# A decoder layer on eight cores: the step order of all five engines rewritten

### Which function is being tuned?

```python
x = x + self_attention(layernorm(x))        # causal, 16 heads of 16, rotary, keys and values from a latent of 64
x = x + cross_attention(layernorm(x), ctx)  # 16 heads of 16, biases b1..b4
x = x + moe(layernorm(x))                   # shared gate/up/down (256) + 8 experts of 128, top 2 by router
# x, ctx: (128, 128, 256) f32; all weights f32
```

### Which lines change?

The step strings of all five engines are replaced. No step other than warm steps is added or taken away, and none moves to another engine; only the order in which each engine takes the chains changes. Warm steps on TensorE go from 33 to 42. Two things are derived from the TensorE string and follow it: which user of a PSUM bank comes before which. The strings were written by a scheduler that was given other prices for transfers and for conflicts at a port.

```diff
     SYNC: (
-        "SWIWWKWIKIIWWKKIWWIIWWKSIWXIIISIXKKFIISIXKFKIFISIXKFKIFISIXKFKFISIXKFFSXKFFXFFGFG"),
+        "WWWKISKWWIIWWKIIWIKWWIWSXIISIKIXIFSKIXIKIFFKSKIXIFIIFKXKKFSIKIFISIXKFFXKSFFXFFGFG"),
     POOL: (
-        "ZZIZZKIIIKIIIIIITSTISTISTSIKIXTIIXTSSTISITSIIIIXXTIITSITSTFSKSFFIIIFFXXTFFFFFTFIIFIFTFSFFFSFFTSFKSFI"
+        "ZZIKZIIIKZIIIIIISTTIITSTSSIKIXIIXTTSSTSTISIIIIXIITSTTITFSISSFIIXFKIXFFFFXFFFTIFFITFTFFIFFFTFSSSFSFII"
...
     SCALAR: (
-        "WWWZIKWWWIKWIKWIIIKIWITSWTKSTIISTSWWTSITSWIWTSXTISXTSIITSWTSICDTCDIDSCDIDCCTDIITSXCTXSTKTSFKTFSDFSCD"
+        "WWWKIWWZKWWKIIWIKWIIIITSTSWTISWTISTSIWTKSITWSXTISWXTSTSWIITTICDSDCDISCDIDCDCTIITSXCTXSTKTSFDSFFKTSCD"
...
     VECTOR: (
-        "IWWWIIWIWIWIKWIKIIWIIKIKITISTWISITSWTSIWIWTSITSISTTXISXTISXTISWIXSTWIWICDTIDCTIDCSIDSTICSXITXDISDTCD"
+        "WWIWIIWWIIKWWKIIIIIWWIKIIISTKITSITSWTISIWTSIWSTISTTXISXTISXTWISXTISIWCDTIWICTDIDSCIDSITCSXIDTXIDSTCI"
...
     TENSOR: (
-        "MMMMMMMMMMMMMMMIMMIMMIKMMIKIMMKIMMMMMIMMIKIMMTSTTISSTITSSITTSSTSMTSTISTSISTTISTTSSXTITSSXITTSSISTTSC"
-        "DTICDDCTICDDCSIDCDSCTDSIDCTDCITDSCTIDTSCXTSTXTSCTSKTSFTSDKFTSDFCDFSCDSFCDISFFCDSCDICDFIFFCTTCFDCDTFF"
-        "DFFFDITFFFITSCFFFITFFXFTSXSFFFFFFTSCKSTCFDFSDTSKDFTSDICTFSCDFCFDICDFSCFFSDCIFSFFCTTCFDCDTFFDFFFDITFF"
...
+        "MMMMMMMMMMMMMMMMMIMMIKIMMMKMMMIMMMMIKIMMMMMMMMIMMMIMMIKSTISTTSITSTSITTSSTSTSTISTSISTTTITSSSXTTISXSTT"
+        "SITSSTICDTSTICDCDIDDCSICDDSTCCDSIDCDTCDITSCTIDTSXTCSTXTSCTSKTSFTSDKFSDFFDCTSCDSFCDFSFICDSCFDIFCDIFTC"
+        "TDCTDFFCIDFSTFFFDFFFTCITFFFISFXCFTFXTSFFFSFFFTKSDCFFSDTSKDTFSIDCTFFSCDFCDICDFSCFFISFDSCFFCTITCFDCDTF"
...
```

More of the change, by code:

```diff
@@ L198 @@
     SYNC: (
-        "SWIWWKWIKIIWWKKIWWIIWWKSIWXIIISIXKKFIISIXKFKIFISIXKFKIFISIXKFKFISIXKFFSXKFFXFFGFG"),
+        "WWWKISKWWIIWWKIIWIKWWIWSXIISIKIXIFSKIXIKIFFKSKIXIFIIFKXKKFSIKIFISIXKFFXKSFFXFFGFG"),
     POOL: (
-        "ZZIZZKIIIKIIIIIITSTISTISTSIKIXTIIXTSSTISITSIIIIXXTIITSITSTFSKSFFIIIFFXXTFFFFFTFIIFIFTFSFFFSFFTSFKSFI"
-        "IFIFFXXTFFFFFTFIIFIFTFSFFFSFFTSFKSFIIFIFFXXTFFFFFTFIIFIFTFSFFFSFFTSFKSFIIFIFFXXTFFFFFTFIIFFTFSFFFSFF"
-        "TSFKSFFXXFFTFFFFTFFFFTFSFFFTFSFSFSFFXXFFFFFFFFFFFFFFFFFFGFFFFGFGFFGGGFGFFFGGGFGFGGFFGGGGFFGG"),
+        "ZZIKZIIIKZIIIIIISTTIITSTSSIKIXIIXTTSSTSTISIIIIXIITSTTITFSISSFIIXFKIXFFFFXFFFTIFFITFTFFIFFFTFSSSFSFII"
@@ L204 @@
+        "KFFIXFXTFFFFFTFIIIFFFSTFFFSFTFSFSFIKFFFIXTIFFFXFFTFIIIFFFSFTFFFFTSSFSKFIIFFXFIFFFFFIFFFSITFFXFTTFFFT"
+        "SSFSFKXFFFFFFTFFFTXFFFFFFFTTFSSSFSFFXFFFFXFFFFFFFFFFFFFFGFFFGFFGFFGGGFGFFGFGGGFGGFFGGGFFGFGG"),
     SCALAR: (
-        "WWWZIKWWWIKWIKWIIIKIWITSWTKSTIISTSWWTSITSWIWTSXTISXTSIITSWTSICDTCDIDSCDIDCCTDIITSXCTXSTKTSFKTFSDFSCD"
-        "FFISFCDFCDIFCFDCTFDFFIFFTFFIIXFFTSXFFFFSCKFTSDTKFSDITFSCFDCFFFSIDCFFCFDCTFDFFIFFTFFIIXFFTSXFFFFSCKFT"
-        "SDTKFSDITFSCFDCFFFSIDCFFCFDCTFDFFIFFTFFIIXFFTSXFFFFSCKFTSDTKFSDITFSCFDCFFFSIDCFFCFDCTFDFFIFFTFFIIXFF"
@@ L208 @@
-        "TSXFFFFSCKFTSDTKFSDTFSCFDCFFSFCDFFDXFTDXCFCFFFFTFFFFTSFFFFTSFCKSDTFSDTFSCFDCFFSFCDFFDXFCXCDFFFFFCFFD"
-        "FFCFFDFFCDFDCDCDCFFFCFFFFGFGGFFGGFGFGGFGGFGFFGFGGFGGFFGGFGGFGGFG"),
-    VECTOR: (
-        "IWWWIIWIWIWIKWIKIIWIIKIKITISTWISITSWTSIWIWTSITSISTTXISXTISXTISWIXSTWIWICDTIDCTIDCSIDSTICSXITXDISDTCD"
[L212 to L215, removed]
@@ L216 @@
-    TENSOR: (
-        "MMMMMMMMMMMMMMMIMMIMMIKMMIKIMMKIMMMMMIMMIKIMMTSTTISSTITSSITTSSTSMTSTISTSISTTISTTSSXTITSSXITTSSISTTSC"
-        "DTICDDCTICDDCSIDCDSCTDSIDCTDCITDSCTIDTSCXTSTXTSCTSKTSFTSDKFTSDFCDFSCDSFCDISFFCDSCDICDFIFFCTTCFDCDTFF"
-        "DFFFDITFFFITSCFFFITFFXFTSXSFFFFFFTSCKSTCFDFSDTSKDFTSDICTFSCDFCFDICDFSCFFSDCIFSFFCTTCFDCDTFFDFFFDITFF"
[L220 to L224, removed]
+        "WWWKIWWZKWWKIIWIKWIIIITSTSWTISWTISTSIWTKSITWSXTISWXTSTSWIITTICDSDCDISCDIDCDCTIITSXCTXSTKTSFDSFFKTSCD"
@@ new lines @@
+        "FSFFCIDCFDIDFCFTFDCIFFFFTFFIIXFSTCFXFFFFTSKFSDTFSIDTCFSFKDCFFSFICFFDCDFCTFDFFIFFTFIIFXSFFTXFFSCFFTKF"
+        "STDFSDICTKFFSDFCFSFIDFCFCDFTFDCFFIFFTFIIFSXFFCTXFFFFSFKTDSTKFSDICFFSDCFFFTISFCDFCDFTFCDIFFFFTFIIFXSF"
+        "CFFTXFFFSFTKSDTFSDTFSCFDCFFSKDCFFDFXTFFDCFFFCFTFFXFSFTFFCFFTSFKSTDFSDTCSFFDCFFSFCFDFDXCFXDFCFFFCFDFF"
+        "FFCFDFFFCDFDCDCFCFFDCFFFFFGGFGGGFGFFGFGGGFGFFGFGGFGFGGFGFGGFGGFG"),
+    VECTOR: (
+        "WWIWIIWWIIKWWKIIIIIWWIKIIISTKITSITSWTISIWTSIWSTISTTXISXTISXTWISXTISIWCDTIWICTDIDSCIDSITCSXIDTXIDSTCI"
+        "TXDCSTXCFSFKIFSDTFCDFFKSDCSFICTDSIITCITFXDXFDFTDIFISCFTXIFSXFTCIFSKCDFFFSKDTFCIFDTCFFISCDSFISICTTFXD"
+        "XFTDFIFISCITFXIFSXTFCFDSCKDFFFSKDFTCDFICFFTDSICFSCTISFTXDIFDFIXTSFCDITIFXSFXFCTIFSKDCFFSFKDFTCIFDCFF"
+        "ICSDFSISTCIFTTXDFDXTIFFISCTFXFSFXTFCDSCKDFFSFKDTFCFTDCFFSCTSDSXFXTFDXCFFDTFSCFXTDFSFTFCSDKCFFSFTDFKC"
+        "FDTCFFSTCSDFSXCXFXDDFXCFDDFCFCCDFFDCFDCFFCFDFFCDFCFCDGFGFGGGGFGFGGFFGGFGFGGFGFG"),
@@ new lines @@
+    TENSOR: (
+        "MMMMMMMMMMMMMMMMMIMMIKIMMMKMMMIMMMMIKIMMMMMMMMIMMMIMMIKSTISTTSITSTSITTSSTSTSTISTSISTTTITSSSXTTISXSTT"
+        "SITSSTICDTSTICDCDIDDCSICDDSTCCDSIDCDTCDITSCTIDTSXTCSTXTSCTSKTSFTSDKFSDFFDCTSCDSFCDFSFICDSCFDIFCDIFTC"
+        "TDCTDFFCIDFSTFFFDFFFTCITFFFISFXCFTFXTSFFFSFFFTKSDCFFSDTSKDTFSIDCTFFSCDFCDICDFSCFFISFDSCFFCTITCFDCDTF"
+        "FFDTFCFDFFFITFSFTIFFFXSTFXSTFSFFTCFFFKSCDFFSDTSKDFSTIDCFTDSCFFCDIDCFSFCSDFIFCFFSCTTCDCFDTFFTDFFFISFF"
+        "FDTCITFFFFIFSXCTSFXFFFTFFFTSKSFCDFSDTDSKFSTICDSFCTFCDFIDCSFDCFFFSCIDSCFFCTFTDCTDFFDTIFFFDFFFCTISTFIF"
+        "FFXSCFSTFFFXSFFFTFKTSCFSDFTDSKDFTSDTCFSCDFCFSDCTFCDSFFSCDFFFTDXFDCFTDFXCTFFFFFCTFSDCFFFSFTFFTFFFSTFC"
+        "FFTSFKSDCSFDSTKTDFSTDCFFDCSFCDSCTDFCFSFCSFDCFFDXCFDXDFFFCFFCFFDDCFDDFFFCFCFFDCFFFCDFFFCDDCDFFCDCDCFC"
+        "DFFFCCDCFFFFFFGFGGGFFFFGFGGGGGFGFFGGFFFGGGGGGFFFGFGGFGFGGGGGFFFGGGFFGG"),
```

### What did one profiled run look like?

The page is one execution under the profiler, slowest core; times in us unless marked ns, Lnnn a source line. Parts: engine busy times, 40 slices in busy tenths (PEclk is TensorE's granted clock), DMA queues, the critical chain, the costliest instruction groups (busy, mean ns, idle before and its releaser), DMA issues.

```text
span 499.8 us, 13841 instructions; the slowest of 8 cores (492.7 to 499.8 us)
## 1 busy us (share of the span) xinstructions
PE 446.6 (89%) x5532; PEld 390.9 (78%) x5532; DVE 351.9 (70%) x927; ACT 226.5 (45%) x494; POOL 233.7 (47%) x305
## 2 busy tenths in 40 slices
PE   7676767799799989998999999999999998977996
PEld 6565656688688978897888888997888887856884
DVE  5755669898687769686887698657855884578443
ACT  2431636556354535453544554454444543442432
POOL 9432716455146732674266625663246223512664
PEclk9897979899899989999999999999999999999999
DMA  7534554312231122303230223122210121002201
GB/s 190 148 87 116 124 182 119 96 42 58 74 115 48 39 80 74 108 17 75 70 123 22 72 66 112 30 51 68 95 47 0 55 86 34 2 24 85 86 1 42
DMA packets 43311, 37.01 MB, mean 74 GB/s; under 512 B 4848, under 2 KB 40432, under 8 KB 42224
## 3 DMA queue, kind: packets, MB, share of 16 engines
q1 hardware_dynamic: 43248, 36.14, 24.9%
HBM read 21.38 MB, written 2.16 MB: 47 GB/s over the span
## 4 chain that ended last, share of the span: by engine, by line
PE 44%; SPq 18%; DVE 14%; POOL 7%; DMA 7%; issue 6%; ACT 3%; POOLq 0%; DVEq 0%; ACTq 0%
SPq L582 12%; PE gate_up_bank L1149 10%; PE down_bank L1149 5%; SPq L586 5%; PE setup_bank L1149 5%; PE out_bank L1344 4%; PE score_bank L1318 3%; PE score_bank L1316 3%; PE score_bank L1327 3%; DMA q_packed_crosso<-cross_qk_lo 2%; DVE top_score L1060 2%; PE out_bank L1352 2%; PE out_bank L1149 2%; DMA coef_rows<-in_wide 2%; POOL hidden_c L729 1%
## 5 line engine op out<-in xcount | busy, mean ns | idle before, releaser
L1060 DVE TENSOR_REDUCE top_score<-score_bank 128x4 bf16<-128x512 f32 x128 | 86.0, 684 | 33.1 <-PE score_bank L1316 32.7
L734 POOL TENSOR_TENSOR hidden_lo<-hidden_c,hidden_hi 128x256 f16<-128x256 f32 x70 | 47.0, 671 | 88.6 <-ACT hidden_hi L869 87.6
L834 ACT ACTIVATE probs<-score_bank 128x512 f32<-128x512 f32 x100 | 57.5, 596 | 48.2 <-PE score_bank L1327 42.7
L1149 PE MATMUL gate_up_bank<-xT_hi_ffn,wide_hi 128*128 128x256 f16 x280 | 76.5, 273 | 0.3 <-ACT coefT_ffn L862 0.3
L1149 PE MATMUL gate_up_bank<-xT_lo_ffn,wide_hi 128*128 128x256 f16 x280 | 76.3, 273 | 0.0
L1149 PE MATMUL gate_up_bank<-xT_hi_ffn,wide_lo 128*128 128x256 f16 x280 | 76.3, 272 | 0.0
L701 POOL TENSOR_SCALAR_AFFINE_SELECT probs<-probs 128x512 f32<-128x512 f32 x64 | 42.8, 675 | 40.2 <-ACT probs L834 40.0
L729 POOL TENSOR_TENSOR hidden_c<-hidden,coef_rows 128x256 f32<-128x256 f32 x56 | 40.8, 729 | 43.8 <-DVE hidden L1125 41.7
L1115 DVE SCALAR_TENSOR_TENSOR gated<-tanh_sb,gate_up_bank 128x256 f32<-128x256 f32 x70 | 29.2, 417 | 35.3 <-ACT tanh_sb L855 34.7
L869 ACT CAST hidden_hi<-hidden_c 128x256 f16<-128x256 f32 x70 | 28.3, 404 | 45.3 <-POOL hidden_c L729 43.3
L855 ACT ACTIVATE tanh_sb<-gate_up_bank 128x256 f32<-128x256 f32 x70 | 26.8, 383 | 45.6 <-PE gate_up_bank L1149 45.5
(11 more groups left out here) (276 smaller groups left out, 1262.3 us busy)
## 6 DMA issues: line engine op xcount, KB each, us to landing
coef_rows<-coef_scratch_ffn SPq DMA_DIRECT2D x7, 1024.0 KB, 4.9
x_in<-in_x SPq DMA_DIRECT2D x8, 256.0 KB, 2.9
ctxT_in<-in_ctxT SPq DMA_DIRECT2D x16, 128.0 KB, 3.0
x_again<-in_x SPq DMA_DIRECT2D x8, 256.0 KB, 3.1
q_packed_selfo<-self_qk_hi SPq DMA_DIRECT2D x64, 32.0 KB
k_packed_crosso<-cross_qk_hi SPq DMA_DIRECT2D x32, 64.0 KB, 2.5
k_packed_selfo<-self_qk_hi SPq DMA_DIRECT2D x64, 32.0 KB
q_packed_crosso<-cross_qk_hi SPq DMA_DIRECT2D x32, 64.0 KB, 2.6
```

What stands on the lines that cost most here:

```text
L734: nc.gpsimd.tensor_tensor(f.hidden_lo[:, n % 2, :], f.hidden_c[:, n % 2, :], f.hidden_hi[:, n % 2, :], ALU.subtract).then_inc(f.hidden_lo_ ...
L834: nc.scalar.activation(probs[s][:, g * HG:(g + 1) * HG, :], bank[:, :].rearrange("p (h q) -> p h q", h=HG), ACT.Exp, scale=SCORE_SCALE).th ...
L1060: nc.vector.reduce_max(top_score[s][:, heads:heads + HG], banks[0][:, :].rearrange("p (h k) -> p h k", h=HG), AX_X).then_inc(maxed[z][s].s ...
L1149: last = mm(dst, a, b, start=(n == 1 and not opened), stop=(closes and n == 3 * len(pairs)), skip_group_check=True)
```

### How long did it take before?

| what | value |
|---|---|
| time, median of 3 runs (lowest to highest) | 503.28 us (503.04 to 503.72) |
| the profiled execution's own time | 501.51 us |
| its span on the slowest core | 499.8 us |
| spans of the eight cores | 492.7 to 499.8 us |
| PE, DVE, ACT, POOL busy share | 89%, 70%, 45%, 47% |
| DMA, mean rate over the span | 74 GB/s |

### Faster or slower?

Run time went down by 3.1%.

The new strings take 488.04 us (median; 486.85 to 488.72) where the kernel before, measured beside it, takes 503.5 us. The ratio is 0.9687, with a 95% interval of 0.9656 to 0.9718: 3.1% faster, or 15.5 us. The forecast was 500.3 us.

A forecast was written before the change was run, and what follows sets the result against it. TensorE was taken to bound the middle, with idle time to win only at the ends. The sum was 503.3 - 3.5 (opening) - 1 (end) + 1.5 (middle) = 500.3 us, with a range of 493 to 509.

The forecast's parts named there:

- 3.5 us won in the opening: First 100 us, TensorE idle for 29: the new order wins 3.5 us, an eighth of that idle time.
- 1 us won at the end: Last 50 us, where TensorE is idle for 8.5 us: the new order wins 1 us.
- 1.5 us lost in the middle: Middle, TensorE almost never idle: giving up the old regular pattern, with misjudged waits stalling an engine, loses 1.5 us.
- What an order can win lies at the ends.: TensorE bounds the middle, at most some 0.6 us to win in 50; it idles 29 us in the first 100, 8.5 in the last 50.
- Three weight loads ahead of the residual load should bring chunks forward.: Opening, SyncE's new string: three weight loads precede the residual load that began it, bringing weight chunks forward; no size given.
- Nine more warm steps cost 1 us and give as much back by the clock.: Nine added warm steps, 5.2 us busy, mostly in the opening's idle time: 1 us delay, as much back by higher clock.
- The slower outcome that was foretold: Five middle blocks each wait 1.5 us longer, opening wins only 3: about 508 us; chance of slower by over 0.2%, 0.38.

### Why was the prediction right in its place and wrong in its size?

The forecast was 500.3 us, from 503.3 by 3.5 us won in the opening, 1 us won at the end and 1.5 us lost in the middle. The kernel took 488.04 us.

**Main cause.** The kernel became 15.5 us faster because the new order removes waits in the opening. In SyncE's queue the packing of the cross-attention keys no longer delays that of the self-attention queries and keys, ScalarE no longer splits weights of the experts ahead of the first copies and exponentials that TensorE waits for, and TensorE has more warm steps in the waits that are left, so its clock falls less. Three parts of that were undone in the new kernel, one at a time:

| undone in the new kernel | ratio to before | given back |
|---|---|---|
| nothing | 0.9687 | |
| place of the cross-key packs in SyncE's queue (blocks 0 and 1) | 0.9802 | 5.8 us |
| place of three weight splits on ScalarE | 0.9767 | 4.0 us |
| number and places of TensorE's warm steps (33 for 42) | 0.9767 | 4.0 us |
| all three | 0.9933 | 12.4 us |

The three together are 79% of the gain. By the intervals of the ratios a single part is known to some 2.5 to 3 us and the three together to 2 us, so which of the three is the largest is not settled. The other 3.4 us are in other moves, and which was not tried. With the three parts undone the first residual sum, behind the first block's self-attention, comes at 73.9 us (median of the eight cores; 73.0 in the old kernel, 61.7 in the new one), so they are the whole lead up to there; the other moves act behind it.

**"What an order can win lies at the ends."** Right. The lead was 9.6 us at the first residual sum (64.1 against 73.7 us on the slowest cores) and 15.6 us at the first feed-forward result (165.3 against 180.9 us). The forecast had 1 us won at the end: from the fifth of the eight results to the end of the span the new kernel is some 3 us faster (the lead grows from 11.2 to 14.6 us, medians of the eight cores).

**"3.5 us won in the opening, an eighth of its idle time."** This term failed. The opening won 15.6 us on the slowest cores, 14.4 by the medians. The eighth came from no measurement, and ScalarE's waits for weight chunks that come through one staging tile, 15.9 us in the first 100 us, were named but got no term of their own. The idle time of TensorE in the first 100 us went from 29 to 16 us, 5.1 of those 13 us by more warm steps, and the clock's share came on top. Core 4 shows both parts up to its first result, which comes at 163.6 and not 178.2 us: TensorE's time idle or in warm steps fell from 34.5 + 17.4 to 20.3 + 22.1 us, which is 9.5 us, and its other work took 126.3 before and 121.2 us after, 5.1 us less by the higher clock. The stretch also ended too early: from 100 to 150 us TensorE was busy for 45.63 us before and 48.80 after, and the lead grew by 6 us behind the first residual sum. What the trace of the old kernel offered was the question which waits a new order can take away: SyncE issued without a break from 23.5 to past 69 us, and an expert's weight chunk, needed only past 120 us, stood in ScalarE's order ahead of a copy of the attention's output that TensorE waited 4.23 us for. In the new kernel that wait of TensorE is gone, and ScalarE's waits for the same staging tile fell from 15.9 to 5.4 us.

**"Three weight loads ahead of the residual load should bring chunks forward."** In the new kernel it did: the loads of the two chunks that held up this copy in the old kernel were issued at 41.8 and 52.9 us and not at 59.9 and 60.4. But the forecast reasoned from the SyncE string alone, and alone it costs time. With SyncE's new string and the four old ones the kernel took 515.56 us, ratio 1.0244, since the second of these chunks was then issued at 63.2 us and the one behind it at 77.0 and not 69.3 us. Moving two weight splits of ScalarE and VectorE behind the attention's copies and sums in the old kernel, with SyncE's string as it was, gave 508.03 us, ratio 1.0077. With the new strings up to the first residual sum and the old order behind it the kernel took 500.92 us: ScalarE then stood 13.34 us at a chunk that SyncE's queue had late, and all but 3.6 us of the gain was gone. So the place of a load, of its split and of what stands behind it have to fit each other. Which of the new strings would help alone besides SyncE's was not tried. The Trainium skill, "PSUM — Partial Sum Buffer", section "Engine vs sequencer instructions", says that the queues of ScalarE, VectorE and GpSimd are strictly first in, first out; the trace agrees: nothing behind the weight split started in those 13.34 us.

**"Nine more warm steps cost 1 us and give as much back by the clock."** The size of the warm steps was right (5.2 us foretold, 24.1 - 19.0 = 5.1 measured), their effect was not: the forecast had them at nothing net, and with 33 of them in their old places the new kernel took 492.08 us, 4.0 us more, and the mean clock fell from 0.995 to 0.989.

**The clock as an amplifier.** Behind the long waits TensorE worked at 1.2 in place of 2.4 GHz: after 4.23 us of idleness a group of four f32 turns took 0.85 us, where it takes 0.43 us in the new kernel at full clock. By the mean granted clock of 0.973 and 0.976 (die medians) a core of the old kernel spent, as an estimate, 2 x 0.026 x 496 = 26 us at half clock, one of the new kernel 2 x 0.005 x 482 = 5 us. The Trainium skill, "TensorE: Matmul & The Clock Gate", section "Terms", counts half of the throttled time as penalty. By that rule it would be 10 us here, as an estimate. The traces show less: TensorE's busy time without warm steps fell from 446.6 - 19.0 = 427.6 to 449.3 - 24.1 = 425.2 us on the slowest cores, 2.4 us. But the slowest core after has the lowest clock of its run (0.986). Core 4, where the clock went from 0.978 to 0.999, was busy for 443.5 - 17.4 = 426.1 us before without warm steps and 442.9 - 22.1 = 420.8 us after, so there the faster work is worth 5.3 us. The rest of the half-clock time passed, as far as the traces tell, in waits, where it costs nothing.

**"1.5 us lost in the middle."** Right in kind, and about 3 us: from 250 to 300 us TensorE is busy for 1.2 to 2.5 us less than before on every core, and from the first to the fifth result the lead falls from 14.4 to 11.2 us (medians). The end wins it back, so from the first result to the last the two kernels differ by only 0.9 us on the slowest cores. In the sum of the forecast these two terms nearly cancelled as well, and the miss lies in the opening. The slower outcome that was foretold, about 508 us by 1.5 us lost in each of five middle blocks, did not come about.

### What carries over to other kernels?

When every engine takes its steps in order, look in the opening for a step that is needed late but stands early (here the weights of experts, needed past 120 us, ahead of an attention copy that could start at 61 us), and for the queue that feeds it: count the transfers in a queue and multiply by the issue time of one. Move the step, its load and its neighbour on the next engine together: here two splits moved without their loads made the kernel 0.8% slower, and the loads and packs moved without the engines' steps 2.4%. In sizing a new order, sum the waits in the chain that are a matter of order alone, add the half-speed work behind each, and do not take a flat share of the idle time.

### What did the runs show of the hardware?

- SyncE's queue held work up while the DMA engines had room: from 25 to 50 us of the old kernel they were busy for 39% of the time, from 50 to 100 us for 48%. A packing transfer was issued every 0.66 us (twelve in 7.97 us from 23.53 us), a plain load took 0.34 to 0.51 us. In the opening of the old kernel over 45 us went by in this way. Twelve such transfers of cross keys put back ahead of self-attention packs cost 5.8 us.
- TensorE's clock followed the waits: the die medians were 0.995 after, 0.989 with fewer warm steps, 0.988 with three weight splits put back, 0.983 with the packs put back, 0.979 with all three parts undone, 0.964 with two weight splits moved alone and 0.958 with SyncE's string alone, and the times rose in the same order, 488, 492, 493, 495, 501, 508 and 516 us. The new order up to the first residual sum alone had 0.974 and 0.976, and 501 us. Clock and time go together; that the clock alone makes the difference was not isolated, since each of these runs has other waits too.
